# First mixture of experts: a list of tokens and one gather per block, in place of a scatter of rows

## The chip, the cores and the metric

One core of one Trainium2 chip. The time is the device time of one launch in microseconds (us). TensorE is the engine of matrix products (PE in the profile), VectorE is DVE, ScalarE is ACT, GpSimd is POOL and SyncE, which issues most transfers, is SP. A transfer is started by an instruction in an engine's queue and runs on 16 DMA engines.

## The reference, cut to what matters

The whole is a chain of four gated layers over x of 16 x 128 tokens and 256 channels. The change touches the second layer's feed-forward part, a mixture of 8 experts of which each token takes 2:

```python
x = hidden_states.reshape(-1, h)                      # 2048 tokens, 256 channels
logits = x @ gate_w.T                                 # 8 experts
mult, sel = _route(logits)                            # two experts and their weights
combine = jnp.einsum('tk,tke->te', mult, one_hot(sel, E))
h1 = jnp.einsum('th,eih->eti', x, w1)                 # I = 512
h3 = jnp.einsum('th,eih->eti', x, w3)
act = jax.nn.silu(h1) * h3
y = jnp.einsum('eti,ehi->eth', act, w2)
out = jnp.einsum('eth,te->th', y, combine)
```

(x is the normalised x of the layer; its result is gated and added to x.)

## The kernel before, in words

Every engine has one instruction list, written out by hand; the stages follow one another in it, and semaphores order the engines. Sixteen sequences b of 128 tokens lie with the token s on the partition, so `x[s, b*256 + c]`. This is the first mixture's part (m1_... and m4_... in the code):

- The weights of the 8 experts are loaded in 24 chunks and split into a bf16 high and low half during the stages before (`m1_sync_weights`, `m1_high`); they stay in SBUF.
- x is normalised in four groups of four sequences (`m1_vector`, L239), and stored as a high half (ScalarE, L1099) and a low half (GpSimd, L1068) in `m4_rows`: 512 bf16 numbers, 1 KB, a token. TensorE turns x and forms the router's scores (`routed_tensor`).
- `m1_route` finds the two experts and their weights, on VectorE. `m4_places` gives each (token, choice) a place: experts take whole blocks of 128 places, 39 blocks (NB1) at most. TensorE counts with two products (L1142, L1143). The two places of each token become integers `m4_idx` (L999); the expert of each block, as an offset into the weights, is `m4_eoff` (L1005).
- The scatter: GpSimd issues 32 indirect writes (`m1_pool`, L1076), one for each choice and sequence, of 128 rows of 1 KB, into `expert_rows` in DRAM, which has been filled with zeros at the start of the kernel (L937).
- The block loop: SyncE reads each block of 128 rows with a transposing read (`rows_in`, L1199) into one of three buffers `m4_xg`; a buffer is free when the up products three blocks earlier are done. TensorE forms 12 up products (`up`, L1155), ScalarE the tanh (L1128), VectorE the product (L1029, L1031), ScalarE the high half (L1133), GpSimd the low half (L1081); TensorE turns them (`turn_hidden`, L1167), VectorE copies (L1037), TensorE forms 12 down products (`down`, L1177), and ScalarE writes the result to `expert_outs` (L1119, L1121). TensorE's order is up(j), down(j-2), turn_hidden(j-1).
- In the same loop the keys of the next attention are prepared: SyncE loads them (`a2_keys_load`, L1275), ScalarE and VectorE split them (L1283, L1289), SyncE writes them (L1294).
- Behind the loop GpSimd fetches the two results of each token with the same `m4_idx` (`bring_back`, L1089).

Of the kernel before, what the change touches and what calls it, by code (L numbers as in the profile page):

```python
# [17 lines left out]
BF16 = mybir.dt.bfloat16  # L18
ALU = mybir.AluOpType
# [6 lines left out]
GB = 4  # L26
# [91 lines left out]
def program(nc, dram):  # L118
    ctx = ExitStack()
    with ctx:  # L120
# [74 lines left out]
        out_done = sem("out_done")  # L195

        WB_LOADED = {3: 16, 7: 32}
        RT_LOADED = {4: 16 * 2, 6: 16 * 6}

        block = ctx.enter_context(nc.Block())  # L200
        vt, at_, pt = Tally(dve_step), Tally(act_step), Tally(pool_step)
# [624 lines left out]
        NGAT = 4  # L826
        EXPERT_ORDER = (5, 6, 7, 3, 4, 0, 1, 2)
        m1_w = work[:, NWORK - E1 * EW:NWORK].bitcast(BF16)
        m4_zero = work[:, NWORK - C:NWORK].bitcast(BF16)
        c4 = carver(work, NWORK - E1 * EW)  # L830
        m4_rows = wb.bitcast(BF16).rearrange("p (b c) -> p b c", c=2 * C)
        m4_xT = xT
# [12 lines left out]
        m4_tot = c4(E1 * B)  # L845
        m4_cum = c4(E1 * B)
        m4_seg = c4(E1 * B)
        m4_pos = [c4(B) for _ in range(2)]
        m4_idx = [c4(B).bitcast(mybir.dt.int32) for _ in range(2)]
        m4_nb, m4_cnb, m4_base = c4(E1), c4(E1), c4(E1)  # L850
        m4_iota = c4(NB1)
# [57 lines left out]
                                 stop=True).then_inc(m1_res, 1)  # L909

        def m1_low_out(act, k):
            if k == 6:
                act.wait_ge(load["rt"], RT_LOADED[4])
            _, _, at = m1_chunk(k)
            w = CH // 2
            for half in range(2):
                o = half * w
                act.wait_ge(m1_res, 2 * k + half + 1)
                last = nc.scalar.activation(m1_w[:, at + EW + o:at + EW + o + w], bank[6 + half][:, :], ACT.Copy)
            last.then_inc(m1_wlo, 1)  # L920
# [13 lines left out]

        def m1_sync_weights(sp):
            sp.wait_ge(consts_ready, 1)
            sp.dma_start(dram["slots"].rearrange("(n p) c -> p n c", p=P),  # L937
                         m4_zero.unsqueeze(1).to_broadcast([P, NB1, 2 * C])).then_inc(load["rt"], 16)
            for k in range(24):
                e, part, _ = m1_chunk(k)  # L940
                if k >= 2:
                    sp.wait_ge(m1_wlo, k - 1)
                sp.dma_start(stg[:, (k % 2) * CH:(k % 2 + 1) * CH],
                             dram["experts1"][e][:, part * CH:(part + 1) * CH]).then_inc(m1_stg[k % 2], 16)

        def m1_route(dve):
# [8 lines left out]
            for n, (one, mult) in enumerate(((one1, mult1), (one2, mult2))):  # L955
# [14 lines left out]
                if n == 0:  # L970
                    step(nc.vector.scalar_tensor_tensor(lg, one1, -1e30, lg, ALU.mult, ALU.add))

        def m4_places(dve):

            step = stepper(dve)
            lg, eq, one1, one2, fac, dif, ex, prod, rank = r3
            seg = m4_seg.rearrange("p (e b) -> p e b", b=B)
            step(nc.vector.memset(m4_seg, 1.0))
            step(nc.vector.memset(seg[:, :, 0:1], 0.0))
            step(nc.vector.memset(m4_past, 1.0))  # L980
            step(nc.vector.tensor_tensor_scan(m4_iota, m4_past[:, 0:NB1], m4_past[:, 0:NB1], 0.0, ALU.mult, ALU.add))
            dve.wait_ge(m4_scored, 2)
            tot = m4_tot.rearrange("p (e b) -> p e b", b=B)
            cum = m4_cum.rearrange("p (e b) -> p e b", b=B)
            step(nc.vector.tensor_copy(tot, bank[5][:, P:2 * P].rearrange("p (b e) -> p e b", e=E1)))
            step(nc.vector.tensor_tensor_scan(m4_cum, m4_seg, m4_tot, 0.0, ALU.mult, ALU.add))
            step(nc.vector.tensor_scalar(m4_nb, cum[:, :, B - 1], 1.0 / P, 63.5 / P, ALU.mult, ALU.add))
            step(nc.vector.tensor_scalar(m4_nb, m4_nb, MAGIC, MAGIC, ALU.add, ALU.subtract))
            step(nc.vector.tensor_tensor_scan(m4_cnb, m4_past[:, 0:E1], m4_nb, 0.0, ALU.mult, ALU.add))
            step(nc.vector.tensor_tensor(m4_base, m4_cnb, m4_nb, ALU.subtract))  # L990
            step(nc.vector.tensor_tensor(m4_cum, m4_cum, m4_tot, ALU.subtract))
            step(nc.vector.scalar_tensor_tensor(cum, m4_base.unsqueeze(2).to_broadcast([P, E1, B]), float(P), cum,
                                                ALU.mult, ALU.add))
            step(nc.vector.tensor_tensor(rank, bank[5][:, 0:P].rearrange("p (b e) -> p b e", e=E1),
                                         m4_cum.rearrange("p (e b) -> p b e", b=B), ALU.add))
            for k, one in enumerate((one1, one2)):
                step(nc.vector.tensor_tensor(prod, one, rank, ALU.mult))
                step(nc.vector.tensor_reduce(m4_pos[k], prod, AX.X, ALU.add))
                nc.vector.tensor_copy(m4_idx[k], m4_pos[k]).then_inc(m4_routed, 1)  # L999
            past = m4_past.rearrange("p (j e) -> p j e", e=E1)  # L1000
            step(nc.vector.tensor_tensor(past, m4_iota.unsqueeze(2).to_broadcast([P, NB1, E1]),
                                         m4_cnb.unsqueeze(1).to_broadcast([P, NB1, E1]), ALU.is_gt))
            step(nc.vector.tensor_reduce(m4_ef, past, AX.X, ALU.add))
            step(nc.vector.tensor_scalar(m4_ef, m4_ef, float(E1 - 1), float(2 * EW), ALU.min, ALU.mult))
            nc.vector.tensor_copy(m4_eoff, m4_ef).then_inc(m4_routed, 1)  # L1005

        def m1_vector(dve):
            n = 3
            ln_stats(dve, n)
            for g in range(NG):  # L1010
                p = g % 2
                if g >= 2:
                    dve.wait_ge(tr_ready, TR_AT[4] + g)
                    dve.wait_ge(m4_lo, g - 1)
                dve.wait_ge(rstd_ready, n * NG + g + 1)
                for b in range(GB):
                    last = normalise(p, g, b, xn[:, p, b * C:(b + 1) * C])
                last.then_inc(xn_ready, 1)
            m1_route(dve)
            m4_places(dve)  # L1020
            a2_key_columns(dve)
# [22 lines left out]
                if j % 2 == 1 and 0 <= j // 2 - 2 < B:  # L1044
                    a2_keys_low(dve, j // 2 - 2)
        def returned(dve, b):
            dve.wait_ge(m4_back[b % NGAT], 32 * (b // NGAT + 1))
            g1, g2 = m4_gat[b % NGAT]
            vt.add(nc.vector.scalar_tensor_tensor(xb(b), g1, r2[2][:, b:b + 1], xb(b), ALU.mult, ALU.add))
            dve.wait_ge(dve_step, vt.now())  # L1050
            nc.vector.scalar_tensor_tensor(xb(b), g2, r2[3][:, b:b + 1], xb(b), ALU.mult, ALU.add).then_inc(m4_fin, 1)
            dve.wait_ge(m4_fin, b + 1)
            vt.add(token_stats(b))
            if b % GB == GB - 1:
                dve.wait_ge(dve_step, vt.now())
                for t in range(b + 1 - GB, b + 1):
                    last = nc.vector.bn_aggr(mv[:, t, :], stats[:, t, :])
                vt.add(last)
                dve.wait_ge(dve_step, vt.now())
                at = slice(b + 1 - GB, b + 1)  # L1060
                nc.vector.tensor_scalar(veps[:, at], mv[:, at, 1], EPS, None, ALU.add).then_inc(var_ready, 1)

        def m1_pool(pool):
            ln_root(pool, 3)
            for g in range(NG):
# [2 lines left out]
                nc.gpsimd.tensor_tensor(m4_rows[:, g * GB:(g + 1) * GB, C:2 * C],  # L1068
                                        xn[:, g % 2, :].rearrange("p (b c) -> p b c", c=C), hi,
                                        ALU.subtract).then_inc(m4_lo, 1)  # L1070
            pool.wait_ge(m4_lo, NG)
            pool.wait_ge(load["rt"], RT_LOADED[4])
            for k in range(2):
                pool.wait_ge(m4_routed, k + 4)
                for b in range(B):
                    nc.gpsimd.indirect_dma_start(dram["slots"], bass.IndirectOffsetOnAxis(m4_idx[k][:, b:b + 1], 0),  # L1076
                                                 m4_rows[:, b, :], None).then_inc(m4_rows_out, 16)
            for j in range(NB1):
                pool.wait_ge(m4_hi, NG + j + 1)
                h = m4_hs[j % 2]  # L1080
                nc.gpsimd.tensor_tensor(h[:, I1:2 * I1], m4_a[j % 2], h[:, 0:I1], ALU.subtract).then_inc(m4_lo, 1)  # L1081
            for n in range(2):
                pool.wait_ge(m4_out[n], 16 * ((NB1 - 1 - n) // 2 + 1))

        def bring_back(pool, b):
            if b >= NGAT:
# [52 lines left out]
        def m1_tensor(pe):  # L1139
# [31 lines left out]
            def down(j, w):  # L1171
# [9 lines left out]
                                                stop=m == MI1 - 1 and (a, b) == SPLIT[2])  # L1181
                last.then_inc(m4_down, 1)

            pe.wait_ge(m1_wlo, 24)
            pe.wait_ge(m4_routed, 6)
            weights = {}
            for j in range(NB1 + 2):
                if j < NB1:
# [6 lines left out]
        def m1_sync(sp):  # L1195
            def rows_in(j):
                if j >= 3:
                    sp.wait_ge(m4_up, j - 2)
                sp.dma_start_transpose(m4_xg[j % 3].rearrange("p (q r) -> p q r", r=P),  # L1199
                                       dram["slots"][j * P:(j + 1) * P, :]).then_inc(m4_blk_in[j % 3], 16)  # L1200

            sp.wait_ge(m4_rows_out, 16 * 2 * B)
            for b in range(2):
                a2_keys_load(sp, b)
            for j in range(NB1):
                rows_in(j)
                if j % 2 == 0 and 2 <= j // 2 - 3 < B:
                    a2_keys_load(sp, j // 2 - 3)
                if j % 2 == 0 and 0 <= j // 2 - 5 < B:
# [1280 lines left out]
        def _(pool):  # L2490
# [1 line left out]
            nc.gpsimd.memset(identb[:, :], 0.0)  # L2492
            nc.gpsimd.memset(ones[:, :], 1.0)
            nc.gpsimd.memset(onesb[:, :], 1.0)
            nc.gpsimd.memset(m4_zero, 0.0)
            pt.add(nc.gpsimd.memset(tri[:, :], 1.0))
            pool.wait_ge(pool_step, pt.now())
            nc.gpsimd.affine_select(out=tri[:, :], in_=tri[:, :], compare_op=ALU.is_ge, fill=0.0, base=-1,
# [110 lines left out]
```

## Time and profile before

| what | us |
|---|---|
| median of 3 runs | 1340.13 |
| lowest, highest | 1338.34, 1343.03 |
| the profiled execution, whole | 1340.17 |
| its span, first to last instruction | 1338.4 |
| busy in it: PE, DVE, ACT, POOL | 948.3, 910.2, 514.6, 596.5 |
| POOL L1076, 32 indirect writes | 369.7 to 409.3 |
| the block loop's products (L1155) | 418.0 to 589.1 |

The profile is of one execution. A row names the engine, the line of the code and the tiles, with durations in us (or ns where a mean of one is given). "issue" is time in which an engine waited for nothing that the profile shows. The chain of waits goes back from the last instruction to what released it each time. A transfer's "landing" is counted from its issue.

### The profile page before, as it was taken

Reading aid. Unit: us, or ns where it says so; the run is one execution under the profiler, and the core shown is the slowest. Engines: PE = TensorE matmul, PEld = TensorE weight load, DVE = VectorE, ACT = ScalarE, POOL = GpSimd, SP = SyncE. Lnnn points to the kernel's source line nnn. Section 1 sums busy time; section 2 is a strip of 40 time slices with the busy share of each in tenths; the row PEclk is TensorE's granted clock in tenths of the full one; section 3 lists DMA queues with packets and bytes.
Section 4 is the critical chain, followed back from the end, with each engine's and each line's share of the span. In section 5 each row is a group of like instructions: output and inputs, shape, how many; then the busy total and the mean of one; then the engine's idle time right before and its main releaser. Section 6 shows DMA issues by size and latency. Waiting matters only on the chain.

```text
span 1338.4 us, 19263 instructions
## 1 busy us (share of the span) xinstructions
PE 948.3 (71%) x6458; PEld 597.1 (45%) x6458; DVE 910.2 (68%) x1843; ACT 514.6 (38%) x957; POOL 596.5 (45%) x616
## 2 busy tenths in 40 slices
PE   1554657877404999988266666668975899894798
PEld 1221436665202666655133333324443666674355
DVE  5999687999501556546978788547773898984432
ACT  1622532110301444443266667523321456563421
POOL 2401007986373333337567767740002444444743
PEclk9777888999756999999555555579996899895899
DMA  9222001220022355646211140013203101100000
GB/s 356 93 78 63 0 1 38 74 78 16 0 94 87 111 149 138 156 127 209 84 39 39 31 96 19 18 39 82 55 1 102 28 13 29 27 10 0 0 33 32
DMA packets 87263, 88.57 MB, mean 66 GB/s; under 512 B 33400, under 2 KB 73720, under 8 KB 86656
## 3 DMA queue, kind: packets, MB, share of 16 engines
q1 hardware_dynamic: 78048, 71.67, 19.0%
q0 software_dynamic: 3504, 10.56, 2.8%
q10 hardware_dynamic: 5616, 5.11, 1.1%
q8 instruction: 55, 0.90, 0.3%
q14 instruction: 40, 0.33, 0.1%
HBM read 56.60 MB, written 24.87 MB: 61 GB/s over the span
## 4 chain that ended last, share of the span: by engine, by line
PE 39%; DVE 32%; issue 12%; POOL 8%; DMA 4%; ACT 2%; SPq 2%; DVEq 0%; ACTq 0%; POOLq 0%
PE bank L1155 8%; DVE work L1409 4%; PE bank L2451 4%; DVE wq L759 4%; PE bank L1177 4%; PE bank L2270 3%; POOL expert_rows L1076 2%; PE bank L2290 2%; DVE work L460 2%; DVE work L750 2%; DVE stats L208 2%; DVE xn L239 2%; PE bank L249 2%; PE bank L1829 2%; PE bank L2461 2%
## 5 line engine op out<-in xcount | busy, mean ns | idle before, releaser
L1155 PE MATMUL bank<-work,stg 128*128 x468 | 110.1, 387 | 54.9 <-issue 54.8
L236 POOL TENSOR_TENSOR rstd<-veps,nhalf 128x4 f32<-128x4 f32 x32 | 33.1, 1083 | 191.9 <-DVE veps L227 179.5
L1081 POOL TENSOR_TENSOR wq<-stg,wq 128x512 bf16<-128x512 f32 x39 | 59.6, 1529 | 122.5 <-ACT wq L1133 122.5
L1029 DVE SCALAR_TENSOR_TENSOR stg<-xn,bank 128x512 f32<-128x512 f32 x39 | 26.8, 688 | 122.9 <-ACT xn L1128 122.9
L1409 DVE TENSOR_REDUCE work<-bank 128x2 f32<-128x512 f32 x128 | 82.0, 682 | 32.3 <-PE bank L1544 32.3
L1520 ACT ACTIVATE work<-bank 128x512 f32<-128x512 f32 x128 | 69.3, 594 | 72.9 <-PE bank L1565 72.7
L1345 POOL TENSOR_TENSOR xn<-work,xn 128x512 bf16<-128x512 f32 x64 | 79.1, 1259 | 31.7 <-ACT xn L1529 31.7
L1155 PEld LDWEIGHTS bank<-work,stg 128*128 128x128 bf16 x468 | 45.4, 99 | 103.3 <-issue 59.7
L2034 POOL TENSOR_TENSOR work<-work,a_c 128x512 f32<-128x512 f32 x64 | 66.1, 1049 | 41.5 <-DVE a_c L2093 41.5
L249 PE MATMUL bank<-ident,xn 128*128 128x128 f32 x160 | 31.9, 374 | 68.8 <-DVE xn L239 68.8
L718 POOL TENSOR_TENSOR work<-ctxT 128x256 f32<-128x256 f32 x128 | 74.5, 612 | 7.7 <-PE bank L809 7.2
L2290 PE MATMUL bank<-work 128*128 128x17 f32 x512 | 69.2, 269 | 5.8 <-ACT work L2207 5.8
L2270 PE MATMUL bank<-work 128*128 128x512 f32 x128 | 72.9, 659 | 0.0
L2290 PEld LDWEIGHTS bank<-work 128*128 128x128 f32 x512 | 68.9, 209 | 8.5 <-ACT work L2207 4.4
L2451 PE MATMUL bank<-work 128*128 128x512 bf16 x288 | 64.4, 386 | 7.3 <-POOL work L2381 5.2
L759 DVE TENSOR_REDUCE wq<-work 128x64 f32<-128x512 f32 x64 | 68.1, 1069 | 0.0
L895 ACT ACTIVATE work<-stg 128x1024 bf16<-128x1024 f32 x24 | 25.1, 1055 | 108.7 <-DMA stg<-in_experts 108.7
L1345 POOL TENSOR_TENSOR stg<-work,stg 128x512 bf16<-128x512 f32 x48 | 55.1, 1164 | 13.8 <-ACT stg L1529 13.8
L2184 ACT ACTIVATE work<-work 128x512 f32<-128x512 f32 x64 | 40.0, 626 | 55.1 <-POOL work L2034 55.1
L1797 ACT ACTIVATE work<-bank 128x512 f32<-128x512 f32 x52 | 31.0, 597 | 77.2 <-PE bank L1822 31.2
L249 PEld LDWEIGHTS bank<-ident,xn 128*128 128x128 f32 x160 | 27.2, 196 | 74.4 <-DVE xn L239 73.2
L2090 DVE TENSOR_TENSOR work<-bank,work 128x512 f32<-128x512 f32 x64 | 43.9, 686 | 23.8 <-PE bank L2270 23.2
(320 smaller groups left out, 2536.9 us busy)
## 6 DMA issues: line engine op xcount, KB each, us to landing
stg<-in_experts SPq DMA_DIRECT2D x24, 512.0 KB, 3.6
xT<-in_keys SPq DMA_DIRECT2D x16, 512.0 KB, 4.4
expert_rows<-work SPq DMA_DIRECT2D x1, 4992.0 KB, 33.8
expert_outs<-xn ACTq DMA_DIRECT2D x39, 128.0 KB, 1.7
key_halves<-xT SPq DMA_DIRECT2D x16, 256.0 KB, 4.5
work<-key_halves SPq DMA_DIRECT2D x16, 256.0 KB, 6.8
query_halves<-work SPq DMA_DIRECT2D x48, 64.0 KB
work<-query_halves SPq DMA_DIRECT2D x32, 96.0 KB, 2.3
```

What stands on the lines that cost most here:

```text
L249: last = nc.tensor.transpose(out[2 * p + c][:, b * P:(b + 1) * P], src(p, b, c), idt)
L718: last = nc.gpsimd.tensor_tensor(conv_kv[h % 2][:, c * KV:(c + 1) * KV].rearrange("p (b i j) -> p b i j", i=HD1, j=HD1), k.unsqueeze(3).to ...
L759: nc.vector.tensor_reduce(conv_s[p].rearrange("p (a s) -> p a s", s=S)[:, :, (h - 1) * HD1:h * HD1], conv_z[(h - 1) % 3].rearrange("p (a i ...
L1081: nc.gpsimd.tensor_tensor(h[:, I1:2 * I1], m4_a[j % 2], h[:, 0:I1], ALU.subtract).then_inc(m4_lo, 1)
L1155: last = nc.tensor.matmul(bank[1 + 2 * (j % 2) + u][:, :], m4_xg[j % 3][:, (a * CK + c) * P:(a * CK + c + 1) * P], w[:, o:o + I1], start=c ...
L1345: nc.gpsimd.tensor_tensor(p[:, 2 * C:4 * C], a2_p[n % 4], p[:, 0:2 * C], ALU.subtract).then_inc(a2_lo, 1)
L1409: nc.vector.tensor_reduce(a2_nmax[b % 2][:, 2 * h:2 * h + 2], bank[n % 2][:, :].rearrange("p (q l) -> p q l", q=2), AX.X, ALU.max, negate= ...
L1520: nc.scalar.activation(a2_p[n % 4], bank[2 + hh][:, :], ACT.Exp).then_inc(a2_exp, 1)
L2034: nc.gpsimd.tensor_tensor(pv, pv, m.unsqueeze(2).to_broadcast([P, 4, S]), ALU.subtract).then_inc(a3["sub"], 1)
L2270: nc.tensor.matmul(bank[j][:, :], a3_qm[q % 2][:, o * S:(o + 1) * S], a3_kz[q % 2][:, j * GT:(j + 1) * GT], start=True, stop=True).then_in ...
L2290: last = nc.tensor.matmul(bank[6][:, h * A3V:(h + 1) * A3V], a3_pT[k % 2][:, n * P:(n + 1) * P], a3_va[:, (q * H3 + h) * A3V:(q * H3 + h + ...
L2451: last = nc.tensor.matmul(bank[n % 4][:, :], f3_w(layer, w)[:, o:o + P], rhs, start=k == 0, stop=k == len(steps) - 1)
```

## The change

- No zero fill and no scatter. Each group of `m4_rows` is written to `token_rows` in DRAM as it is, row 16 s + b for token s of sequence b (four writes by SyncE, each behind its low half).
- The places are turned into a list of tokens. VectorE splits each place into block and place within the block. For each of 32 columns t (choice and sequence) it makes a matrix `m4_oh` of 128 x 128, which is one where token s has place r, and beside it `m4_ohid`, 2 x 39 columns with the parts 16 s and b of the row's number in the column of the block. TensorE adds up 32 products of the two into bank 6: at partition r and column j stands the row number of the token at place r of block j. VectorE adds the parts and makes integers of them (`m4_tok`). Empty places get row 0.
- Some constants for that are made ahead of the routing (`m4_counts`), two steps of `m4_places` among them.
- Each block is fetched by one indirect read of GpSimd (`block_rows`) from `token_rows` into one of four SBUF buffers: the first four ahead of the loop, that of block j+4 behind the low half of block j and the landing of block j's transpose. SyncE's transpose of block j waits for it and reads SBUF.
- In SyncE's queue the first three transposes come ahead of the key loads, and the key loads wait for TensorE's list as well.

```diff
         def m1_sync_weights(sp):
             sp.wait_ge(consts_ready, 1)
-            sp.dma_start(dram["slots"].rearrange("(n p) c -> p n c", p=P),
-                         m4_zero.unsqueeze(1).to_broadcast([P, NB1, 2 * C])).then_inc(load["rt"], 16)
...
+        def m4_counts(dve):
+            step = stepper(dve)
+            step(nc.vector.memset(m4_past, 1.0))
+            step(nc.vector.tensor_tensor_scan(m4_iota, m4_past[:, 0:NB1], m4_past[:, 0:NB1], 0.0, ALU.mult, ALU.add))
+            step(nc.vector.tensor_tensor_scan(m4_rank, ones[:, :], ones[:, :], -129.0, ALU.mult, ALU.add))
+            nc.vector.tensor_copy(m4_rankb, m4_rank)
+            for k in range(2):
+                nc.vector.tensor_scalar(m4_bidx[:, k * B:(k + 1) * B], m4_iota[:, 0:B], -1.0, None, ALU.add)
+            step(nc.vector.tensor_tensor(m4_rank, m4_rank, ident[:, :], ALU.mult))
+            step(nc.vector.tensor_reduce(m4_p16, m4_rank, AX.X, ALU.add))
+            step(nc.vector.tensor_scalar(m4_p16, m4_p16, float(B), float(B * P), ALU.mult, ALU.add))
...
             for k, one in enumerate((one1, one2)):
                 step(nc.vector.tensor_tensor(prod, one, rank, ALU.mult))
                 step(nc.vector.tensor_reduce(m4_pos[k], prod, AX.X, ALU.add))
+            step(nc.vector.tensor_scalar(m4_blk, m4_pos2, 1.0 / P, -63.5 / P, ALU.mult, ALU.add))
+            step(nc.vector.tensor_scalar(m4_blk, m4_blk, MAGIC, MAGIC - 1.0, ALU.add, ALU.subtract))
+            nc.vector.scalar_tensor_tensor(m4_in_blk, m4_blk, -float(P), m4_pos2, ALU.mult, ALU.add)
+            step(nc.vector.tensor_tensor(m4_ohj, m4_iota.unsqueeze(1).to_broadcast([P, 2 * B, NB1]),
+                                         m4_blk.unsqueeze(2).to_broadcast([P, 2 * B, NB1]), ALU.is_equal))
+            nc.vector.tensor_scalar(m4_ohid[:, :, 0:NB1], m4_ohj, m4_p16, None, ALU.mult)
+            step(nc.vector.tensor_tensor(m4_ohid[:, :, NB1:2 * NB1], m4_ohj,
+                                         m4_bidx.unsqueeze(2).to_broadcast([P, 2 * B, NB1]), ALU.mult))
+            for t in range(2 * B):
+                nc.vector.tensor_scalar(m4_oh[:, t, :], m4_rankb, m4_in_blk[:, t:t + 1], None,
+                                        ALU.is_equal).then_inc(m4_routed, 1)
+            for k in range(2):
                 nc.vector.tensor_copy(m4_idx[k], m4_pos[k]).then_inc(m4_routed, 1)
...
             nc.vector.tensor_copy(m4_eoff, m4_ef).then_inc(m4_routed, 1)
+            dve.wait_ge(m4_scored, 3)
+            step(nc.vector.tensor_copy(m4_ids, bank[6][:, 0:NB1]))
+            step(nc.vector.tensor_tensor(m4_ids, m4_ids, bank[6][:, NB1:2 * NB1], ALU.add))
+            nc.vector.tensor_copy(m4_tok, m4_ids).then_inc(m4_routed, 1)
...
-            pool.wait_ge(m4_lo, NG)
-            pool.wait_ge(load["rt"], RT_LOADED[4])
-            for k in range(2):
-                pool.wait_ge(m4_routed, k + 4)
-                for b in range(B):
-                    nc.gpsimd.indirect_dma_start(dram["slots"], bass.IndirectOffsetOnAxis(m4_idx[k][:, b:b + 1], 0),
-                                                 m4_rows[:, b, :], None).then_inc(m4_rows_out, 16)
+            pool.wait_ge(m4_rows_out, 16 * NG)
+            pool.wait_ge(m4_routed, M4_PLACED)
+            for j in range(NGX):
+                block_rows(j)
             for j in range(NB1):
                 pool.wait_ge(m4_hi, NG + j + 1)
                 h = m4_hs[j % 2]
                 nc.gpsimd.tensor_tensor(h[:, I1:2 * I1], m4_a[j % 2], h[:, 0:I1], ALU.subtract).then_inc(m4_lo, 1)
+                if j + NGX < NB1:
+                    pool.wait_ge(m4_blk_in[j % 3], 16 * (j // 3 + 1))
+                    block_rows(j + NGX)
...
+        def block_rows(j):
+            nc.gpsimd.indirect_dma_start(m4_gx[j % NGX], None, dram["trows"],
+                                         bass.IndirectOffsetOnAxis(m4_tok[:, j:j + 1], 0)).then_inc(m4_back[j % NGX], 16)
...
+            for t in range(2 * B):
+                pe.wait_ge(m4_routed, 3 + t + 1)
+                last = nc.tensor.matmul(bank[6][:, 0:2 * NB1], m4_oh[:, t, :], m4_ohid[:, t, :], start=t == 0,
+                                        stop=t == 2 * B - 1)
+            last.then_inc(m4_scored, 1)
             pe.wait_ge(m1_wlo, 24)
-            pe.wait_ge(m4_routed, 6)
+            pe.wait_ge(m4_routed, M4_PLACED)
...
             def rows_in(j):
                 if j >= 3:
                     sp.wait_ge(m4_up, j - 2)
+                sp.wait_ge(m4_back[j % NGX], 16 * (j // NGX + 1))
                 sp.dma_start_transpose(m4_xg[j % 3].rearrange("p (q r) -> p q r", r=P),
-                                       dram["slots"][j * P:(j + 1) * P, :]).then_inc(m4_blk_in[j % 3], 16)
-
-            sp.wait_ge(m4_rows_out, 16 * 2 * B)
+                                       m4_gx[j % NGX]).then_inc(m4_blk_in[j % 3], 16)
+
+            for g in range(NG):
+                sp.wait_ge(m4_lo, g + 1)
+                sp.dma_start(dram["trows"].rearrange("(s b) c -> s b c", b=B)[:, g * GB:(g + 1) * GB, :],
+                             m4_rows[:, g * GB:(g + 1) * GB, :]).then_inc(m4_rows_out, 16)
+            for j in range(3):
+                rows_in(j)
+            sp.wait_ge(m4_scored, 3)
             for b in range(2):
                 a2_keys_load(sp, b)
             for j in range(NB1):
-                rows_in(j)
+                if j >= 3:
+                    rows_in(j)
```

`m4_oh`, `m4_ohj` and `m4_ohid` lie in xT, free by then; the four buffers `m4_gx` lie in `wb`, over the part of `m4_rows` that has been written out.

## Rows read from the trace of the kernel before

**Rows 1.** Page part 4: the chain that ended last, shares by line.

```profile
PE bank L1155 8%; DVE work L1409 4%; PE bank L2451 4%; DVE wq L759 4%; PE bank L1177 4%; PE bank L2270 3%; POOL expert_rows L1076 2%; PE bank L2290 2%; DVE work L460 2%; DVE work L750 2%; DVE stats L208 2%; DVE xn L239 2%; PE bank L249 2%; PE bank L1829 2%; PE bank L2461 2%
```

**Rows 2.** The chain in order of time, 346 to 440 us: start, us, what.

```profile
369.73 1.31 POOL expert_rows L1076
371.33 0.96 POOL expert_rows L1076
...
409.28 2.41 DMA expert_rows<-wb,work
412.55 4.38 DMA stg<-expert_rows
416.93 1.09 issue
418.03 5.31 PE bank L1155 x12
```

**Rows 3.** VectorE's timeline, 355.2 to 371.1 us: start, us, line, shapes [idle before].

```profile
355.26 0.29 DVE L951 COPY work<-bank 128x128 f32<-128x128 f32 x1 [8.13 <-PE bank L298]
...
364.63 0.32 DVE L980 MEMSET work<- 128x312 f32 x1
...
365.25 0.29 DVE L985 COPY work<-bank 128x128 f32<-128x128 f32 x1
...
368.56 0.17 DVE L999 CAST work<-work 128x16 int32<-128x16 f32 x1
368.65 0.28 DVE L997 TENSOR_TENSOR work<-work 128x128 f32<-128x128 f32 x1
368.96 0.29 DVE L998 TENSOR_REDUCE work<-work 128x16 f32<-128x128 f32 x1
...
369.37 0.48 DVE L1001 TENSOR_TENSOR work<-work 128x312 f32<-128x312 f32 x1
...
370.61 0.40 DVE L1005 CAST work<-work 128x39 int32<-128x39 f32 x1
```

**Rows 4.** Stage: busy PE, PEld, DVE, ACT, POOL; clock, DMA share, GB/s.

```profile
428.20:589.00 160.80, 160.68 (x1172) 103.55 (x1173) 90.83 (x125) 71.98 (x126) 57.34 (x37) 1.00 0.51 130
```

**Rows 5.** The timeline of all engines, 412 to 470 us.

```profile
450.00 2.75 PE L1155 MATMUL bank<-work,stg 128*128 x12
...
454.34 2.75 PE L1155 MATMUL bank<-work,stg 128*128 x12
...
455.63 2.07 POOL L1081 TENSOR_TENSOR wq<-stg,wq 128x512 bf16<-128x512 f32 x1 [3.26 <-ACT wq L1133]
...
459.91 1.15 POOL L1081 TENSOR_TENSOR wq<-stg,wq 128x512 bf16<-128x512 f32 x1 [2.22 <-ACT wq L1133]
```

**Rows 6.** VectorE: line 582, a timeline row, two groups by line and shape.

```profile
L582 DVE TENSOR_SCALAR work<-ident,f0s x2: 281/284/288, 128.2 to 128.4; 128x128 f32<-128x128 f32 x2
...
193.79 4.27 DVE L730 SCALAR_TENSOR_TENSOR wb<-ident,rows,wb 128x128 f32<-128x128 f32 x16
...
L2397 DVE TENSOR_TENSOR x<-x,work 128x1024 f32<-128x1024 f32 x4 | 4.6, 1220 | 0.0
...
L2072 DVE TENSOR_SCALAR work<-work 128x1024 f32<-128x1024 f32 x4 | 2.8, 694 | 0.1
```

**Rows 7.** The timeline of all engines, 412 to 470 us, TensorE.

```profile
427.36 0.62 PE L1167 MATMUL bank<-identb,wq 128*128 128x128 bf16 x8 [1.25 <-POOL wq L1081]
```

**Rows 8.** Line 1089, the gathers behind the loop.

```profile
DMA to landing us min/median/max: 2.7/3.3/6.4
```

**Rows 9.** Line 1199, the transposing reads of the loop.

```profile
DMA to landing us min/median/max: 2.5/2.9/4.7
```

**Rows 10.** The page's part 6: DMA issues, KB each, us to landing.

```profile
xT<-in_keys SPq DMA_DIRECT2D x16, 512.0 KB, 4.4
expert_rows<-work SPq DMA_DIRECT2D x1, 4992.0 KB, 33.8
```

**Rows 11.** Line 895: ns least, median, most; first and last start.

```profile
L895 ACT ACTIVATE work<-stg x24: 1039/1057/1057, 59.5 to 309.1; 128x1024 bf16<-128x1024 f32 x24
```

More of the change, by code:

```diff
@@ L197, in program @@
         WB_LOADED = {3: 16, 7: 32}
-        RT_LOADED = {4: 16 * 2, 6: 16 * 6}
+        RT_LOADED = {4: 16, 6: 16 * 5}
         block = ctx.enter_context(nc.Block())
@@ L828, in program @@
         m1_w = work[:, NWORK - E1 * EW:NWORK].bitcast(BF16)
-        m4_zero = work[:, NWORK - C:NWORK].bitcast(BF16)
         c4 = carver(work, NWORK - E1 * EW)
@@ L847, in program @@
         m4_seg = c4(E1 * B)
-        m4_pos = [c4(B) for _ in range(2)]
+        m4_pos2 = c4(2 * B)
+        m4_pos = [m4_pos2[:, n * B:(n + 1) * B] for n in range(2)]
+        m4_blk, m4_in_blk = c4(2 * B), c4(2 * B)
+        m4_rank = c4(P)
+        m4_rankb = c4(P, BF16)
+        m4_p16 = c4(1)
+        m4_bidx = c4(2 * B)
+        m4_ids = c4(NB1)
+        m4_tok = c4(NB1).bitcast(mybir.dt.int32)
+        cx = carver(xT, B * C)
+        m4_oh = cx(2 * B * P, BF16).rearrange("p (t r) -> p t r", r=P)
+        m4_ohj = cx(2 * B * NB1, BF16).rearrange("p (t j) -> p t j", j=NB1)
+        m4_ohid = cx(2 * B * 2 * NB1, BF16).rearrange("p (t j) -> p t j", j=2 * NB1)
+        NGX = 4
+        m4_gx = [wb[:, n * C:(n + 1) * C].bitcast(BF16) for n in range(NGX)]
+        M4_PLACED = 3 + 2 * B + 4
+        GX_IN = [16 * len(range(n, NB1, NGX)) for n in range(NGX)]
         m4_idx = [c4(B).bitcast(mybir.dt.int32) for _ in range(2)]
@@ L911, in m1_low_out @@
         def m1_low_out(act, k):
-            if k == 6:
-                act.wait_ge(load["rt"], RT_LOADED[4])
             _, _, at = m1_chunk(k)
@@ L979, in m4_places @@
             step(nc.vector.memset(seg[:, :, 0:1], 0.0))
-            step(nc.vector.memset(m4_past, 1.0))
-            step(nc.vector.tensor_tensor_scan(m4_iota, m4_past[:, 0:NB1], m4_past[:, 0:NB1], 0.0, ALU.mult, ALU.add))
             dve.wait_ge(m4_scored, 2)
@@ L1018, in m1_vector @@
                 last.then_inc(xn_ready, 1)
+            m4_counts(dve)
             m1_route(dve)
@@ L1046, in returned @@
         def returned(dve, b):
-            dve.wait_ge(m4_back[b % NGAT], 32 * (b // NGAT + 1))
+            dve.wait_ge(m4_back[b % NGAT], GX_IN[b % NGAT] + 32 * (b // NGAT + 1))
             g1, g2 = m4_gat[b % NGAT]
@@ L2494, in _ @@
             nc.gpsimd.memset(onesb[:, :], 1.0)
-            nc.gpsimd.memset(m4_zero, 0.0)
             pt.add(nc.gpsimd.memset(tri[:, :], 1.0))
@@ L2597 @@
         dram[name] = nc.dram_tensor(f"in_{name}", a.shape, _mybir.dt.from_np(a.dtype), kind="ExternalInput").ap()
-    dram["slots"] = nc.dram_tensor("expert_rows", (NB1 * P, 2 * C), BF16, kind="Internal").ap()
+    dram["trows"] = nc.dram_tensor("token_rows", (B * S, 2 * C), BF16, kind="Internal").ap()
     dram["yslots"] = nc.dram_tensor("expert_outs", (NB1 * P, C), F32, kind="Internal").ap()
```

## The prediction

> **What bounds the kernel now.** I read the page's share of the chain that ended last first: no line holds more than 8% of the span, and two lines of the first mixture stand in it, the up products (L1155, 8%) and the scatter of rows (L1076) [rows 1]. The chain in order of time then shows why the scatter is there. From 369.73 to 409.28 us GpSimd issues 32 indirect writes and nothing else happens; the distance between two is (409.28 - 371.33) / 30 = 1.265 us, and only the last one's 2.41 us of transfer shows. After it come one transposing read (4.38 us), 1.09 us until TensorE's first product, and the block loop at 418.03 [rows 2]. The VectorE timeline tells what stands before: the router's scores arrive at 355.26 after 8.13 us of idle VectorE, and the second place is reduced at 368.96 + 0.29 = 369.25 us [rows 3]. The rows by stage say what the loop is bound by: in 160.8 us TensorE is busy for 160.68, at a granted clock of 1.00 (its 2.4 GHz level), with the DMA engines at 0.51 [rows 4]. A block takes 454.34 - 450.00 = 4.34 us [rows 5]. So the stretch from 369.25 to 418.03, 48.8 us, is bound by issuing on one queue, and what follows it by TensorE.
>
> **The change: what it removes.** On the path: everything from 369.25 to 418.03. Ahead of that, two steps of the places (a memset and a scan, from 364.63 to the next step at 365.25: 0.62 us) move to m4_counts, and the first integer copy, which held the next step up by 0.09 us, moves behind. So the second place is reduced at 369.25 - 0.62 - 0.09 = 368.54 us [rows 3].
>
> m4_counts itself has nine small steps of at most 312 numbers. The dearest of that size takes 0.48 us (L1001), so they are under 9 x 0.5 = 4.5 us; VectorE idles 8.13 us there [rows 3], and that idle hides them. Without the cover they would cost that.
>
> **What it adds on VectorE.** The rates: 1024 f32 elements from two inputs take 1.22 us [rows 6], and 312 take 0.48 (L1001, [rows 3]), so 0.74 / 712 = 1.04 ns an element; 1248 elements cost 0.48 + 936 x 0.00104 = 1.45, with the gap 1.49 us. 1024 elements with one input take 0.69 us [rows 6], so 1248 some 0.8.
> - Three steps on 32 numbers, like the small steps of the page at 0.17 to 0.2: 0.5 us in all.
> - m4_ohj 1.49, the first half of m4_ohid 0.8 (up to 1.49), the second half 1.49: 3.8 us.
> - 32 comparisons of 128 elements with a number per partition, none waiting for another. Nearest row: two such products of L582 take 0.28 each and start 0.2 apart (128.2 and 128.4). Dearest: 16 of L730 in 4.27, 0.27 each. Both in [rows 6]. Cheapest: the 0.09 from the integer copy to the next step, 368.56 to 368.65 [rows 3]. I take L582, the same operation on the same size: 32 x 0.20 = 6.4 us, ends 2.9 and 8.5.
> - The two integer copies 0.3, then the four steps of the blocks' experts as before (369.37 to 371.01, 1.64 us, [rows 3]).
> - Then the wait for TensorE's list, and three steps of 39 numbers: 0.7 us.
>
> The page "VectorE: DVE Perf Modes" of the Trainium skill ("The perf-mode tier table") says that a single-source operation on bf16 in SBUF may run four elements a cycle where f32 runs two. By that the comparisons would take about 0.17 us instead of 0.20, 5.3 us instead of 6.4, and the sum would be 1.1 us shorter; no row here has the form.
>
> TensorE's 32 products (78 columns) follow the comparisons one by one. Eight bf16 products of 128 columns take 0.62 us, 0.08 each [rows 7], twice that at the lower clock: below 0.20, so VectorE sets their pace and the last one is done under the 1.64 us of the experts' steps. If they took 0.27 each, it would be 2 us more; that is inside the range. So the token list is ready at 368.54 + 0.5 + 3.8 + 6.4 + 0.3 + 1.64 + 0.7 = 381.9 us.
>
> **From the list to the first product.** GpSimd began 1.0 us after the copy it waited for (368.73 to 369.73), and its first issue took 1.31 instead of 0.96, 0.35 more [rows 2, 3]. A gather of 128 rows of 1 KB is L1089's: 2.7, 3.3 or 6.4 us to landing (least, median, most) [rows 8]. So the first block's rows are in SBUF at 381.9 + 1.0 + 0.35 + 3.3 = 386.6. The transposing read: 2.5, 2.9 or 4.7 us from DRAM [rows 9]; the first one's 4.38 came behind two 512 KB key loads, which now come later. From an SBUF source no row shows it; I take 3.3 and keep 2.5 and 4.7. Then 1.09 us as before: TensorE starts at 386.6 + 0.1 + 3.3 + 1.1 = 391.1 us. **Saved: 418.03 - 391.1 = 26.9 us.** Later blocks follow in time: gathers leave 1.27 us apart, and the first block takes 5.31 us [rows 2].
>
> **What lies beside.** The four writes of the tokens' rows are 512 KB each, in a queue with nothing else to do: they need only what is made of the normalised rows, about when the router's scores come (355.26, [rows 3]), and 512 KB land in 4.4 us [rows 10]. Even if all four left only then, one behind the other, they would have landed at 355.3 + 17.6 = 373, before the list. The zero fill of 4992 KB (33.8 us to landing, [rows 10]) goes: it was behind all the loads that the first stage needs, and ahead only of the expert weights, whose first use is at 59.5 us [rows 11], after it has landed. I cost its end at nothing; were a weight late, ScalarE's wait would show it. The key loads move behind the first transposes and the token list; their first use is in the loop's fifth round, 17 us later.
>
> **The loop.** Each block now has a gather on GpSimd, behind the low half of the hidden values, and SyncE's transpose waits for it; behind that wait stand the key loads and key writes. GpSimd idles 2.22 us or more before each low half [rows 5], and a gather takes 0.96 + 0.3: it fits. The ring: block k's up products start at 450.00, its low half ends at 455.63 + 2.07 = 457.70, 7.7 us later [rows 5]. Then the gather of block k+4 (0.3 + 3.3) and its transpose (0.1 + 2.9): landed 14.3 us after block k's start, needed at 4 x 4.35 = 17.4. So 3.1 us to spare, and no cost. DMA: 0.51 of the engines moved 130 GB/s [rows 4], 566 KB a block; 128 KB more of the same kind make it about 0.63.
>
> A rule speaks against that. The page "SBUF — State Buffer" of the Trainium skill ("Who interferes with whom") says that VectorE, in its modes with both ports, locks GpSimd out for the whole instruction, and GpSimd then can't write the descriptors of its DMAs. The trace has a stretch of that kind: the low half takes 2.07 us in the blocks in which VectorE prepares keys and 1.15 in the others [rows 5]. If a gather were stretched by as much (0.9 us), 14.3 becomes 15.2, still under 17.4: the sum stays, but the ring rival below gains some chance.
>
> **Sum.** The profiled execution took 1340.17 us (span 1338.4), the median of the runs is 1340.13, so they need no correction. 1340.1 - 26.9 = 1313.2; with everything behind the loop moved as a whole, since its loads wait for the loop's ends and not for a fixed time. I say **1313.5 us**. Its own range, with the comparisons at their ends (-3.5 and +2.1), the gather (-0.6, +3.1), the transpose (-0.8, +1.4) and the half (+0.7): 1308 to 1321.
>
> **Rivals.**
> 1. The ring of four is late. If gather and transpose both took their longest, 7.7 + 0.3 + 6.4 + 0.1 + 4.7 = 19.2 us, 1.8 over 17.4, so 0.45 us per block for the 35 blocks from the fifth on: 16 us given back, 1329 us. For it: transposes, key loads, key writes and gathers share the DMA engines. Against: the 6.4 comes from the stretch behind the loop, in which the prepared keys are all read back.
> 2. Slower. The transpose from an SBUF source is far slower than from DRAM. It decides when gather plus transpose pass 12.4 us (7.7 + 0.4 + 12.4 = 20.5 = 17.4 + 4 x 0.77, and 0.77 x 35 = 27). At four times 2.9, 11.6 us, the ring is 7.7 + 0.3 + 3.3 + 0.1 + 11.6 = 23.0, the block 5.75, 1.4 x 35 = 49 us more: 1362 us. For it: no row has this source. Against: the destination and the piece are the same, and the engines have room.
> 3. Same. The loop starts 27 us earlier, but what follows it doesn't: a load or a clock that holds the next stage. Both are against the code, in which the loads behind the loop wait for its last products, and no row shows an absolute time that would hold: 1340 us.
> 4. More than forecast: the loads of the first stage share the engines with the zero fill's 33.8 us. Were they late now, up to 5 us more: 1308 us. Against: what the first stage needs is queued ahead of the fill.
>
> **Chances.** Forecast 0.76, ring late 0.11, more than forecast 0.06, slower 0.04, same 0.03. The range, 1307 to 1325, takes the forecast's own, rival 4 and half of the ring's. What a measurement can tell from no change is about 0.3%, 4 us. Faster 0.93, same 0.03, slower 0.04.
>
> **What would show it.** Right: GpSimd's first gather at 382 to 384 us, TensorE's first up product at 388 to 394, 4.35 us between blocks, no wait of L1155 for the transposes. Wrong: blocks over 4.4 us with TensorE waiting for the transposed rows; transposes that land in over 5 us; comparisons at 0.27 us or more, or TensorE's list later than the experts' steps; GpSimd's low half later than TensorE's turning of the hidden values.

## The result and the profile after

The changed kernel takes 1326.57 us (median of 4 runs, 1323.34 to 1327.85) against 1340.38 before (4 runs, one more than in the table above). The ratio is 0.9897, with a 95% interval from 0.9879 to 0.9915: faster by 13.8 us, where 26.9 were forecast. The time lies outside the range, and about half of the expected gain is missing.

The profiled execution took 1326.87 us, its span is 1325.1. The chain of waits in order of time (start, us, what) shows that the stretch ahead of the loop went as forecast:

```profile
369.97 1.38 DVE xT L1024
371.38 0.55 DVE xT L1026
371.93 1.37 DVE xT L1027
373.32 5.29 DVE xT L1030 x32
...
380.72 0.86 issue
381.57 3.16 DMA wb<-token_rows,work
384.75 3.33 DMA stg<-wb
388.08 1.49 issue
389.57 4.69 PE bank L1198 x11
```

The 39.6 us of issuing of [rows 2] are gone. The 32 comparisons (L1030) take 5.29 us together, 0.165 each; the list is there at 380.66, GpSimd's first gather starts at 381.57, and the first up product at 389.57 in place of 418.03: 28.5 us earlier, although the router's scores came 0.9 us later in this execution (356.15 for 355.26).

But the loop is no longer TensorE's alone. Busy time by stage (from:to, length, then PE, PEld, DVE, ACT, POOL, the granted clock, DMA share, GB/s), from the third block's up products to the last's:

```profile
399.20:570.20 171.00, 157.39 (x1135) 100.84 (x1154) 90.04 (x124) 70.31 (x123) 89.11 (x71) 1.00 0.56 149
```

TensorE idles 13.6 us of 171.0 here, at the same clock of 1.00; in the kernel before these 36 blocks took 585.6 - 428.3 = 157.3 us, with TensorE busy throughout [rows 4]. The chain of the changed kernel leads through GpSimd, two transfers, SyncE's queue (SPq) and ScalarE, where the chain of the kernel before stays on TensorE's products between 428 and 586 us:

```profile
422.13 1.16 POOL wq L1117
423.28 0.15 issue
423.43 3.06 DMA wb<-token_rows,work
426.52 0.03 issue
426.55 1.19 SPq L1248
427.74 0.05 issue
427.79 0.57 SPq L1331
428.36 0.05 issue
428.42 5.12 DMA key_halves<-xT
433.57 0.04 issue
433.61 0.04 ACT xT L1339
...
434.67 0.59 ACT xn L1171
```

It is to be read like this. GpSimd makes the low half of a block (L1117) and then fetches the rows of a later one (3.06 us). SyncE's transpose (L1248) waits for them, and behind it in the same queue stand the load of the next keys (L1331) and the write of the split keys (L1350). The write is the transfer that starts at 428.42, and it lands 5.12 us later. ScalarE's key step (L1339) has two buffers and waits for that landing, and the tanh of the next block (L1171), on which everything in the loop hangs, stands behind the key step in ScalarE's list.

Who waited for whom, ScalarE between 389 and 590 us and SyncE's queue between 340 and 600 us (waiter, what it waited for, us in total, times, longest; L1247 and L1248 both belong to the transposing read):

```profile
ACT xT L1339 <- DMA key_halves<-xT: 23.1, 14, 2.9
```

```profile
SPq L1247 <- DMA wb<-token_rows,work: 105.2, 33, 6.4
...
SPq L1248 <- PE bank L1198: 13.4, 13, 4.3
```

In the kernel before ScalarE's key step waited for no transfer. How near it was is seen in its timeline, the one of [rows 5]:

```profile
463.51 0.43 SPq L1294 DMA_DIRECT2D key_halves<-xT  x1
...
469.44 1.15 ACT L1283 ACTIVATE xT<-xT,small 128x1024 bf16<-128x1024 f32 x1 [0.46 <-ACT xn L1119]
```

The landings of the key writes (L1294; least, median, most):

```profile
DMA to landing us min/median/max: 2.0/4.5/5.0
```

The write went off at 463.51 and takes up to 5.0 us, so it had landed by 468.5. ScalarE was free of its last work at 468.98 and began the key step at 469.44: 0.5 to 1 us to spare. In the changed kernel the up products that free the transpose's buffer end at 421.12 + 2.54 = 423.66:

```profile
421.12 2.54 PE L1198 MATMUL bank<-work,stg 128*128 x11
```

The transpose leaves at 426.55, 2.9 us behind that, and the two key transfers behind it are late by as much. In the kernel before the write of 463.51 follows the end of the up products (458.86 + 2.76 = 461.62) by 1.9 us, which is what the transpose (1.19) and the key load (0.58) ahead of it take in the queue.

### The profile page after: what moved, and what is told of

The parts are those of the page before. It is cut to its first block, busy times and chain, and to the rows that moved or that the text cites. A ratio compares the mean times of both kernels' runs of the same rounds, so it can differ in the third digit from the quotient of the medians.

```text
span 1325.1 us, 19384 instructions
## 1 busy us (share of the span) xinstructions
PE 951.5 (72%) x6454; PEld 600.8 (45%) x6490; DVE 925.2 (70%) x1891; ACT 515.2 (39%) x957; POOL 602.8 (45%) x622
## 4 chain that ended last, share of the span: by engine, by line
PE 36%; DVE 34%; issue 13%; POOL 6%; DMA 6%; ACT 2%; SPq 1%; DVEq 0%; ACTq 0%; POOLq 0%
DVE work L1465 4%; PE bank L1198 4%; PE bank L2507 4%; DVE wq L759 4%; PE bank L2326 3%; PE bank L2346 3%; DMA key_halves<-xT 2%; DVE work L460 2%; DVE work L750 2%; PE bank L1220 2%; DVE stats L208 2%; DVE xn L239 2%; PE bank L249 2%; PE bank L1885 2%; PE bank L2517 2%
## 5 line engine op out<-in xcount | busy, mean ns | idle before, releaser
L1198 PE MATMUL bank<-work,stg 128*128 x449 | 105.3, 385 | 20.2 <-issue 19.9
L1117 POOL TENSOR_TENSOR wq<-stg,wq 128x512 bf16<-128x512 f32 x39 | 59.6, 1528 | 91.7 <-ACT wq L1176 91.7
L1220 PE MATMUL bank<-work,wq 128*128 x468 | 57.7, 273 | 5.8 <-ACT xn L1162 4.9
L1401 POOL TENSOR_TENSOR stg<-work,stg 128x512 bf16<-128x512 f32 x48 | 55.1, 1165 | 13.8 <-ACT stg L1585 13.8
```

Of the source, the lines that this page charges most:

```text
L1198: last = nc.tensor.matmul(bank[1 + 2 * (j % 2) + u][:, :], m4_xg[j % 3][:, (a * CK + c) * P:(a * CK + c + 1) * P], w[:, o:o + I1], start=c ...
L1220: last = nc.tensor.matmul(bank[7][:, 0:C], m4_hT[j % 2][:, (a * MI1 + m) * P:(a * MI1 + m + 1) * P], w[:, b * EW + UP + m * C:b * EW + UP ...
L1401: nc.gpsimd.tensor_tensor(p[:, 2 * C:4 * C], a2_p[n % 4], p[:, 0:2 * C], ALU.subtract).then_inc(a2_lo, 1)
```

## The experiments

Three theories were set against each other. A, the queue: what stands behind the transpose that waits for its gather in SyncE's queue is late, and ScalarE waits for it. B, the ring: gather and transpose themselves are too slow for four buffers. C, the load: the gathers' traffic slows the other transfers. A2 in some of the expectations is A as it was put after four_keys: the key load and the key write both leave late. All kernels compute the whole reference.

The table has each kernel's time, the kernel before on the same chip, and from the profiles the 36 blocks of the loop and ScalarE's wait for a transfer at the key step (L1339).

| kernel | us | before | ratio (95%) | 36 blocks, us | key step waits for a transfer, us |
|---|---|---|---|---|---|
| before | 1340.4 | | | 157.3 | 0 |
| after | 1326.6 | 1340.4 | 0.9897 (0.9879 to 0.9915) | 171.0 | 23.1 |
| keys_first | 1313.0 | 1341.7 | 0.9784 (0.9768 to 0.9800) | 158.8 | 1.8 |
| six_gathers | 1312.7 | 1341.7 | 0.9781 (0.9765 to 0.9797) | 159.1 | 2.9 |
| four_keys | 1322.7 | 1341.7 | 0.9868 (0.9840 to 0.9896) | 168.7 | 16.9 |
| load_first | 1316.6 | 1340.8 | 0.9829 (0.9796 to 0.9861) | 161.0 | 6.8 |
| load_first_four_keys | 1313.7 | 1340.8 | 0.9801 (0.9769 to 0.9832) | 158.4 | 0 |
| six_keys_first | 1313.5 | 1339.6 | 0.9800 (0.9787 to 0.9813) | 158.2 | 0 |
| before_late | 1370.2 | 1341.7 | 1.0212 (1.0195 to 1.0229) | 185.9 | 36.2 |
| before_late_keys_first | 1340.6 | 1340.8 | 0.9997 (0.9980 to 1.0013) | 157.3 | 0.5 |
| zero_fill | 1326.3 | 1340.8 | 0.9891 (0.9856 to 0.9927) | 171.6 | 23.9 |

**keys_first.** The key load and write ahead of the transpose:

```diff
             for j in range(NB1):
-                if j >= 3:
-                    rows_in(j)
                 if j % 2 == 0 and 2 <= j // 2 - 3 < B:
                     a2_keys_load(sp, j // 2 - 3)
                 if j % 2 == 0 and 0 <= j // 2 - 5 < B:
                     a2_keys_out(sp, j // 2 - 5)
+                if j >= 3:
+                    rows_in(j)
```

> The changed kernel with the key load and the key write of each even round put ahead of the transpose in SyncE's queue, nothing else. Theory A (the queue): the transpose waits for its gather, the key write behind it leaves 3 us later than before, ScalarE's key step (L1339) waits for its landing (23.1 us in 14 waits) and holds up the tanh behind it. Then the loop returns to 4.35 us a block and the time falls by the 13 us lost in it: 1313 to 1315. Theory B (the ring of four: gather and transpose take too long after the low half): the transposes leave no earlier, 1326 to 1328. Theory C (the gathers load the DMA engines and slow the key write's landing): the load is the same, 1325 to 1328.

1312.96 us. The transposes still wait for their gathers:

```profile
SPq L1247 <- DMA wb<-token_rows,work: 92.7, 32, 6.5
```

But nothing that ScalarE needs at once stands behind them, and the loop is back at 158.8 / 36 = 4.41 us a block. The stretch from 430 to 560 us in the kernel before, the changed kernel and keys_first, in that order:

```profile
430.00:560.00 130.00, 129.98 (x957) 84.22 (x956) 74.33 (x103) 58.82 (x103) 45.45 (x30) 1.00 0.52 134
```

```profile
430.00:560.00 130.00, 118.49 (x854) 75.76 (x866) 67.94 (x93) 54.87 (x95) 69.10 (x54) 1.00 0.62 166
```

```profile
430.00:560.00 130.00, 129.30 (x941) 82.95 (x940) 73.99 (x101) 58.90 (x102) 73.21 (x57) 1.00 0.70 171
```

TensorE's busy time (first number behind the length) falls from 129.98 to 118.49 us and comes back to 129.30, while the DMA engines are busier than ever (0.70) and move 171 GB/s. The ring has four buffers as before and the load is higher, so neither of them makes the loss by itself.

**six_gathers.** Six gather buffers, so that each gather leaves two blocks (8.7 us) earlier; the order in SyncE's queue stays. (The edit is cut. The gathers also get two semaphores more, for which two pairs of the kernel's other semaphores become one each.)

```diff
-        NGX = 4
+        NGX = 6
...
-    ... .then_inc(m4_back[j % NGX], 16)
+    ... .then_inc(m4_gin[j % NGX], 16)
```

> The changed kernel with six gather buffers in place of four: a gather is issued six blocks ahead, so its rows are there 8.7 us earlier and SyncE's transpose never waits for them; the number of gathers is the same, two more stand ahead of the loop. A: SyncE's queue runs as in the kernel before, 1313 to 1315. B: the ring is wider, 1313 to 1315 too. C: the load on the DMA engines is the same, 1325 to 1328.

1312.73 us. SyncE's transposes wait for TensorE again, as before:

```profile
SPq L1249 <- PE bank L1199: 96.0, 36, 4.4
```

The number of gathers is unchanged, which speaks against C a second time. This run alone would not tell A from B; keys_first does.

**four_keys.** Four buffers for the split keys (cut; four semaphores of earlier loads are used again for the writes):

```diff
-        a2_kt = [xT[:, 2048 + n * QP * C // 2:2048 + (n + 1) * QP * C // 2].bitcast(BF16) for n in range(2)]
+        a2_kt = [xT[:, 2048 + n * QP * C // 2:2048 + (n + 1) * QP * C // 2].bitcast(BF16) for n in range(4)]
...
-            if b >= 2:
-                act.wait_ge(a2_kout[b % 2], 16 * (b // 2))
+            if b >= 4:
+                act.wait_ge(a2_ko4[b % 4], A2_KO4[b % 4] + 16 * (b // 4))
```

> The changed kernel with four buffers for the split keys in place of two, so that ScalarE's key step waits for the key write four steps back. SyncE's queue stays as it is. A: the late key write has 8.7 us more to land, ScalarE never waits for it, 1313 to 1315. B: no buffer of its ring is touched, 1326. C: if the landing is only slow (5.1 us for 4.5), this cures it too, 1313 to 1315; the landing itself stays at 5.

1322.70 us: a miss, at most 4 us of the 13. The interval of its ratio overlaps that of the changed kernel; that it gains a little is seen in the profiles, 168.7 us for 171.0 in the 36 blocks. The waits name what came in the write's place:

```profile
ACT xT L1340 <- DMA xT<-in_keys: 16.9, 13, 2.9
```

The key step needs the loaded keys too, and their load stands behind the same transpose. With the write out of the way the load is the one that comes last. Theory A was right about the queue and too narrow about what stands in it.

**before_late.** The kernel before, its transposes issued later and no gather at all:

```diff
                 if j >= 3:
-                    sp.wait_ge(m4_up, j - 2)
+                    sp.wait_ge(m4_up, j - 1)
```

> The kernel before, with its scatter and no gather, in which the transpose of block j waits for the up products of block j-2 in place of j-3: it is issued 4.35 us later, about as late as the gathers make it, and would still land (2.9 us) 1.4 us or more ahead of its use. A: the key writes behind it leave late, ScalarE waits for them, and the loop loses what the changed kernel lost, 13 us or somewhat more: 1351 to 1358. B and C: there is no gather, 1340, at most 1342.

1370.16 us, 28.5 more than before: the sign as expected, the size twice as large and above the range. The chain has the same links without the gather:

```profile
478.14 1.19 SPq L1199
479.33 0.04 issue
479.38 0.58 SPq L1275
479.95 0.04 issue
480.00 5.09 DMA key_halves<-xT
...
485.17 0.04 ACT xT L1283
...
486.23 0.59 ACT xn L1128
```

ScalarE waits longer than in the changed kernel:

```profile
ACT xT L1283 <- DMA key_halves<-xT: 36.2, 14, 4.6
```

The dose is larger: the transpose is held back by a whole block, 4.35 us, where the gathers made 2.9. And the chain closes on itself. Its key writes leave at 458.50, 480.00, 501.70, 523.26, 544.69, 566.54 and 588.08, every 21.6 us, for four blocks that take 17.4 in the kernel before: the late write holds back a tanh and so the up products behind whose end a later transpose, with its key write, stands. Seven such stops of some 4.1 us make up the 28.6 us that the 36 blocks grew by. How the loss grows with the delay was not measured beyond these two points.

**before_late_keys_first.** The same with the key load and write ahead of the transpose, as in keys_first:

> The kernel before with late transposes (1370.2 us measured), and the key load and write ahead of them in SyncE's queue. A2: the transposes are as late as before, but nothing stands behind them, 1340 to 1344. Rival (late transposes cost by themselves, as TensorE waits for their rows): 1355 or more.

1340.64 us, the kernel before to within its interval, and 157.3 us for the 36 blocks. So late transposes cost nothing by themselves here; the 28.5 us came from the two key transfers behind them.

**load_first** and **load_first_four_keys.** Only the key load ahead of the transpose, with two buffers and with four (the four as in four_keys):

```diff
             for j in range(NB1):
+                if j % 2 == 0 and 2 <= j // 2 - 3 < B:
+                    a2_keys_load(sp, j // 2 - 3)
                 if j >= 3:
                     rows_in(j)
-                if j % 2 == 0 and 2 <= j // 2 - 3 < B:
-                    a2_keys_load(sp, j // 2 - 3)
```

> The changed kernel with only the key load ahead of the transpose in SyncE's queue; the key write stays behind it, with two buffers. Four buffers alone gave 4 us of 13, and there ScalarE's key step waited for the key load in place of the write. Theory A2 (both leave late, and the write is the later of the two): freeing the load alone brings next to nothing, 1324 to 1327. Rival (the load is what matters, the write only a label of the trace): 1313 to 1315.

> Both at once: the key load ahead of the transpose, and four buffers for the split keys. The key write still stands behind the transpose that waits for its gather. A2: neither holds ScalarE, the loop is at 4.35 us a block again, 1313 to 1315. Rival (another wait stands behind the two, in the gather's ring): 1318 or more.

The second came out as expected, 1313.66 us. The first did not: 1316.64, 10 us of the 13, where next to nothing was expected. The write still stands behind the transpose, but lands sooner. Its landing (us, least, median, most) in the changed kernel and in load_first:

```profile
DMA to landing us min/median/max: 2.6/4.7/5.2
```

```profile
DMA to landing us min/median/max: 2.3/3.4/4.0
```

In the changed kernel the write of 256 KB is issued 0.6 us behind a load of 512 KB and shares the engines with it; with the load ahead of the transpose it has them more to itself, and its queue is 0.6 us shorter. ScalarE still waits 6.8 us in 7 waits for it, and those are what four buffers take away. That the shared engines make the 1.3 us is a reading of the landings; no run measured it apart.

**zero_fill.** The changed kernel with the zero fill put back into a tensor that nothing reads (cut):

```diff
             sp.wait_ge(consts_ready, 1)
+            sp.dma_start(dram["slots"].rearrange("(n p) c -> p n c", p=P),
+                         m4_zero.unsqueeze(1).to_broadcast([P, NB1, 2 * C])).then_inc(load["f3"], 16)
```

> The changed kernel with the zero fill of 4992 KB put back where it stood, into a tensor that nothing reads. The prediction costs its end at nothing: 1326 to 1328, the changed kernel's time. Rival (the fill held the first stage's loads or the expert weights): 1329 to 1332.

1326.29 us, the changed kernel's time: the fill costs nothing, as forecast, and rival 4 falls.

**six_keys_first.** Both cures of the loop together:

> Both cures together: six gather buffers and the key load and write ahead of the transpose. If the queue was all that the loop lost, either cure alone has taken it (1312.7 and 1313.0) and both together bring nothing more: 1311.5 to 1313.5. If a part of the 1.5 us by which 36 blocks are still longer than in the kernel before is the transposes' wait for the gathers, 1311 or less.

1313.53 us (1311.66 to 1315.25), not less than either alone. Its 36 blocks take 158.2 us, so most of what is still missing against 157.3 is not the transposes' wait for their gathers. The best versions are keys_first and six_gathers, which can't be told apart: 29 us faster than before, and about 14 faster than the change as it is. keys_first only moves two lines behind four others.

## Why the prediction was wrong, point by point

**The stretch ahead of the loop** was right to within 1.5 us: TensorE's first up product at 389.57 for 391.1 forecast. By its terms: m4_ohj 1.45 (1.49 forecast), the first half of m4_ohid 0.55 (0.8), the second 1.45 (1.49), the list at 380.7 (381.9), the gather 3.16 us on the chain (3.3), the transpose 3.33 (3.3), the step to TensorE 1.49 (1.09). The 32 comparisons took 5.29 us for 6.4. The forecast's 0.20 us each came from the f32 row; 5.29 / 32 is 0.165. An estimate of 0.17 had been worked out from the page "VectorE: DVE Perf Modes" of the Trainium skill ("The perf-mode tier table"), by which bf16 from SBUF may run four elements a cycle. The trace agrees with that size. Also right: the row writes and m4_counts are hidden, TensorE's 32 products (5.28 us) keep pace with the comparisons, and the zero fill is worth nothing. The bound on m4_counts was wrong and cost nothing: its nine steps took from 347.96 to 353.48, 5.5 us for at most 4.5, as the 39-element scan (L988) took 1.73 us and a 128-element copy (L990) 2.08, with VectorE idle for 2.66 us behind them.

The source of the transpose was left open, with rival 2 behind it. From SBUF it lands in 2.4, 3.0 and 5.0 us (least, median, most) in load_first, and in 2.4, 3.6 and 5.7 in keys_first, where the DMA engines are at 0.70, against 2.5, 2.9 and 4.7 from DRAM [rows 9]. It is nowhere near the four times of rival 2:

```profile
DMA to landing us min/median/max: 2.4/3.0/5.0
```

The stretch of 0.9 us that the prediction weighed for a gather did not come: the 39 gathers took GpSimd 0.94 to 1.30 us each. None of them ran beside VectorE's key step (L1345), beside which the low halves take 2.07 us, so the run doesn't show what would happen there.

**The step that failed** stands in the prediction's part on the loop: "behind that wait stand the key loads and key writes", and then "no cost". The wait was seen, and what is queued behind it was named; who waits for that was not followed. The slack was counted for the block's own rows alone (3.1 us), where the key write had 0.5 to 1. Nor was the wait's length worked out, though the rows were there. The short low half of [rows 5] ends at 459.91 + 1.15 = 461.06, so the gather behind it, 0.3 + 3.3 us, lands at 464.7, where the transpose could leave at 461.6: 3.0 us late, and 2.9 were measured. The key write of 463.51, its landing of up to 5.0 and ScalarE's key step at 469.44 give the slack of 0.5 to 1. So 2 to 2.5 us of waiting for each of 14 key steps (all but the first two, which find their buffers free), 28 to 35 us, could have been forecast; 23.1 were measured. How much of it reaches TensorE no row tells; it was 13.6 us of idle time, and 13.7 us in the 36 blocks.

The signs that the prediction gave for being wrong were half met: the blocks took 171.0 / 36 = 4.75 us, over 4.4, but none of TensorE's waits in these 36 blocks is put down to the transposed rows.

**The ring rival** had a near time (1329) by luck, with a wrong reason. Its condition was that gather and transpose both take their longest and TensorE waits for the rows; the gathers land in 2.8, 3.3 and 5.1 us, TensorE doesn't wait for the rows, and with the same four buffers keys_first gets the time back. The ring of four does have a part: it makes the transposes wait, as six_gathers shows. What that wait costs is set by the queue behind it.

**A small rest.** The loop's 36 blocks stay 1.5 us longer in keys_first than before (158.8 for 157.3). And behind the loop of the changed kernel the load of the value weights takes 5.96 us where it took 3.62. The chain of the changed kernel, and of the kernel before:

```profile
580.90 5.96 DMA stg<-in_w_vT
586.91 16.45 PE bank L1968 x32
```

```profile
596.36 3.62 DMA stg<-in_w_vT
600.03 15.70 PE bank L1912 x32
```

It is there in the cured kernels too (5.6 us of TensorE's waiting in keys_first, 4.1 before). Up to the first products behind the loop (L1968, before L1912) the account of the changed kernel is then 28.5 us (the start) + 0.6 (the first blocks, 9.6 for 10.2 us) - 13.7 (36 blocks) - 2.3 (that load) = 13.1, where the spans differ by 13.3. Why that load lands later was not tried and stays open, and so does the cause of the 1.5 us.

## What to carry to other kernels

A wait that is added to a transfer delays everything behind it in the issuing queue, and the price is set by the neighbour with the least slack, not only by the transfer itself: here its own rows had 3.1 us to spare and the key write one at most. Put what is ready ahead of what waits. When one blocked neighbour is freed, look for the next in the same queue before counting the gain: four buffers for the write alone gave at most 4 us of 13, as the load stood there too.

## What the runs showed of the hardware

- A transposing read of 128 rows of 1 KB from SBUF landed in 3.0 us median in load_first and 3.6 in keys_first, one from DRAM in 2.9 in the kernel before.
- A gather of 128 rows of 1 KB on GpSimd beside the loop occupied it for 0.97 us, and landed in 3.3 us median in the changed kernel (DMA engines at 0.56) and 3.4 in keys_first. There the engines were at 0.70 while TensorE was busy for 129.3 of 130 us.
- A write of 256 KB issued 0.6 us behind a load of 512 KB took 4.7 us to land (median), and 3.4 where the load left earlier.
